# Ten of 22 adjacency row tiles are no longer stored split by the first product, but split again in layer 1's first run

### What does this kernel compute?

```python
# layer 0
deg = adj.sum(axis=1, keepdims=True) + 1.0
neigh = adj @ features / deg
data = jnp.concatenate([features, neigh], axis=-1)
return data @ W.T
...
# layer 1, A is the adjacency matrix scaled by its row sums
h1 = x @ W1 + b1
n1 = _layernorm(jax.nn.relu(A @ h1) + h1, g1, be1)
h2 = n1 @ W2 + b2
n2 = _layernorm(jax.nn.relu(A @ h2) + n1, g2, be2)
h3 = n2 @ W3 + b3
n3 = _layernorm(jax.nn.relu(A @ h3) + n2, g3, be3)
...
# layer 2 keeps the 700 largest entries of a row; the kernel counts the positive entries of each row for it
```

### What does the change do?

`STAGED` holds the tiles 2, 4, ..., 20. P0 no longer stores these ten. In P1's first run each is loaded whole in f32 from `adjT` into the seventh slot (`aslot(6)`), split by ScalarE (`high`) and VectorE (`low`) into its slot, used, and stored to `scratch` for runs two and three. `high(m + 4)` stands behind `raw(m)` in ScalarE's order, `low(m + 4)` at the end of VectorE's step m; the store of tile q and the raw load of tile q + 2 wait for the low half of q. The counts, which use the same slot, move to runs two and three: one every second step in place of every third.

```diff
--- before.py
+++ after.py
@@ -948,13 +948,15 @@
             s.wait(pool, "lo", t - 2)
             pool.memset(aslot(4 + t % 3)[:, :, NC - t * P:P], 0.0).then_inc(s["zp"], 1)
 
+        STAGED = list(range(2, KT - 1, 2))
+
         class P0:
 
 
             def __init__(self, flow):
                 self.rows = Rows(E0, 4 * D, ["router_b"])
                 self.st = Stage("seq", **{f"d{4 + u}": 16 * len(range(u, KT, 3)) for u in range(3)},
-                                **{f"w{u}": 16 * len(range(u, KT, 4)) for u in range(4)},
+                                **{f"w{u}": 16 * len([t for t in range(u, KT, 4) if t not in STAGED]) for u in range(4)},
                                 hi=KT, lo=KT, used=KT, ev=KT, ag=KT, le=KT, t=KT, zp=1, **Rows.totals())
                 self.flow = flow
                 self.done = [self.st.end(n) for n in ("sr0", "sr1", "sr2", "w0", "w1", "w2", "w3", "lg")]
@@ -974,7 +976,8 @@
                 s = self.st
                 for t in range(KT):
                     s.wait(sp, "lo", t + 1)
-                    sp.dma_start(scratch[t], pslot(t % 4)).then_inc(s[f"w{t % 4}"], 16)
+                    if t not in STAGED:
+                        sp.dma_start(scratch[t], pslot(t % 4)).then_inc(s[f"w{t % 4}"], 16)
                     if t + 3 < KT:
                         self.load(sp, t + 3)
 
@@ -1007,7 +1010,7 @@
                         s.wait(act, "zp", 1)
                     if t >= 4:
                         s.wait(act, "used", t - 3)
-                        s.wait(act, f"w{t % 4}", 16 * (t // 4))
+                        s.wait(act, f"w{t % 4}", 16 * len([z for z in range(t % 4, t, 4) if z not in STAGED]))
                     act.activation(pslot(t % 4)[:, 0], aslot(4 + t % 3), ACT.Copy).then_inc(s["hi"], 1)
 
                 for t in range(3):
@@ -1061,10 +1064,17 @@
 
 
 
+            @staticmethod
+            def landed(n):
+
+                return 16 * len([z for z in range(n % 6, n + 1, 6) if z not in STAGED])
+
             def __init__(self, flow, free, kept):
                 self.rows = Rows(E1, 6 * D, ["gate_b"])
                 T3 = 3 * KT
-                self.st = Stage("seq", **{f"d{u}": 16 * T3 // 6 for u in range(6)}, d6=16 * KT, cb=KT,
+                self.st = Stage("seq", **{f"d{u}": self.landed(T3 - 6 + u) for u in range(6)}, d6=16 * KT, cb=KT,
+                                r=16 * len(STAGED), hi=len(STAGED), lo=len(STAGED),
+                                **{f"w{u}": 16 * len(STAGED[u::3]) for u in range(3)},
                                 used=T3, e1=T3, ev=T3, ag=T3 + KT, le=T3 + KT, ny=2 * KT, xh=2 * KT, xl=2 * KT, mm=2 * KT,
                                 hh=2 * KT, hl=2 * KT, t=T3, dg=14, gm=4, gb=4, **Rows.totals())
                 self.flow, self.free, self.kept = flow, free, kept
@@ -1076,11 +1086,28 @@
             def sp(self, sp):
                 s = self.st
                 after(sp, self.free, self.kept)
+                def store(q):
+                    i = STAGED.index(q)
+                    s.wait(sp, "lo", i + 1)
+                    sp.dma_start(scratch[q], pslot(q % 6)).then_inc(s[f"w{i % 3}"], 16)
+
                 for n in range(3 * KT):
+                    if n - 2 in STAGED:
+                        store(n - 2)
+                    if n in STAGED:
+                        src = io["adjT"].rearrange("(k p) i -> p k i", p=P)[:, :, n * P:(n + 1) * P]
+                        sp.dma_start(aslot(6), src).then_inc(s["r"], 16)
+                        continue
                     s.wait(sp, "used", n - 5)
+                    if n - 6 in STAGED:
+                        i = STAGED.index(n - 6)
+                        s.wait(sp, f"w{i % 3}", 16 * (i // 3) + 16)
+                    if n == KT + 2:
+                        for u in range(3):
+                            s.wait(sp, f"w{u}", 16 * len(STAGED[u::3]))
                     sp.dma_start(pslot(n % 6), scratch[n % KT]).then_inc(s[f"d{n % 6}"], 16)
-                    if n % 3 == 2:
-                        c = n // 3
+                    if n > KT and (n - KT) % 2 == 1:
+                        c = (n - KT) // 2
                         s.wait(sp, "cb", c)
                         sp.dma_start(BIG[:, 6 * SLOT:7 * SLOT], io["adj"][c * P:(c + 1) * P, :]).then_inc(s["d6"], 16)
 
@@ -1119,7 +1146,10 @@
 
                 for n in range(T3):
                     p, t = n // KT, n % KT
-                    s.wait(pe, f"d{n % 6}", 16 * (n // 6) + 16)
+                    if n in STAGED:
+                        s.wait(pe, "lo", STAGED.index(n) + 1)
+                    else:
+                        s.wait(pe, f"d{n % 6}", self.landed(n))
                     s.wait(pe, "e1", n - 1)
                     pr, (h, l) = pslot(n % 6), self.H[p]
                     out = ps[:, n % 2, :]
@@ -1171,10 +1201,22 @@
                     act.activation(gbe[:, i, :, :].rearrange("p w n -> p (w n)"), ps[:, 5 + i, :], ACT.Copy).then_inc(s["gb"], 1)
                 s.wait(act, "gm", 4)
                 act.activation(bgh[:, :], ps[0:1, 4, 0:D], ACT.Copy).then_inc(s["gb"], 1)
+                def high(q):
+
+                    i = STAGED.index(q)
+                    s.wait(act, "r", 16 * i + 16)
+                    s.wait(act, "used", q - 5)
+                    if i >= 3:
+                        s.wait(act, f"w{i % 3}", 16 * (i // 3))
+                    act.activation(pslot(q % 6)[:, 0], aslot(6), ACT.Copy).then_inc(s["hi"], 1)
+
+                high(2)
                 for n in range(1, 3 * KT + 2):
                     m = n - 1
                     if m < 3 * KT:
                         raw(m)
+                    if m + 4 in STAGED:
+                        high(m + 4)
                     if m < 2 * KT:
                         if m % KT:
                             right(m - 1)
@@ -1231,6 +1273,12 @@
                     rows32 = BIG[:, 6 * SLOT:7 * SLOT]
                     v.tensor_scalar(rows32, rows32, 0.0, None, ALU.is_gt, ALU.add, accum_out=cnt[:, c:c + 1]).then_inc(s["cb"], 1)
 
+                def low(q):
+                    i = STAGED.index(q)
+                    s.wait(v, "hi", i + 1)
+                    v.tensor_tensor(pslot(q % 6)[:, 1], aslot(6), pslot(q % 6)[:, 0], ALU.subtract).then_inc(s["lo"], 1)
+
+                low(2)
                 for m in range(3 * KT):
                     t = m % KT
                     add(m)
@@ -1245,19 +1293,21 @@
                     op = norm(m, q)
                     if m < 2 * KT:
                         op.then_inc(s["ny"], 1)
-                        if m % 3 == 1:
-                            count(m // 3)
+                        if m >= KT and m % 2 == 0:
+                            count((m - KT) // 2)
                         s.wait(v, "xh", m + 1)
                         v.tensor_tensor(xt[:, m % 4, 2:4, :], ps[:, 2 + m % 2, 0:D].rearrange("p (f c) -> p f c", f=FT),
                                         xt[:, m % 4, 0:2, :], ALU.subtract).then_inc(s["xl"], 1)
                         if t == KT - 1:
                             right(m)
+                        if m + 4 in STAGED:
+                            low(m + 4)
                         continue
                     v.wait_ge(dv.sem, dv.inc(op))
                     v.wait_ge(dv.sem, dv.inc(v.tensor_tensor(x[:, t, :], x[:, t, :], nrow[:, t, :], ALU.add)))
                     statistics(v, s, t, t % 4)
-                    if m % 3 == 1:
-                        count(m // 3)
+                    if m % 2 == 0:
+                        count((m - KT) // 2)
                     s.wait(v, "le", 2 * KT + 2 * t + 2)
                     newton(v, t % 4, 1).then_inc(s["rs"], 1)
                     rows.low(v, s, t)
```

### What does the profiler show before the change?

The page is one execution under the profiler, slowest core; times in us unless marked ns, Lnnn a source line. Parts: engine busy times, 40 slices in busy tenths (PEclk is TensorE's granted clock), DMA queues, the critical chain, the costliest instruction groups (busy, mean ns, idle before and its releaser), DMA issues. The chain is left out here.

```text
span 2665.2 us, 46982 instructions
## 1 busy us (share of the span) xinstructions
PE 2076.9 (78%) x17062; PEld 1390.5 (52%) x17062; DVE 1572.6 (59%) x2950; ACT 1082.6 (41%) x2336; POOL 445.0 (17%) x464
## 2 busy tenths in 40 slices
PE   5899184899999999359955888369954899997597
PEld 3688152588888888246633667246742222222243
DVE  4666754454544566753356877543365899996633
ACT  5454264412121233345534666435643123233344
POOL 0000553000000000374420001534510000000200
PEclk9899597799999999679977899679966899998689
DMA  4899367055555565332233664422230432321000
GB/s 133 259 356 297 103 145 237 13 216 219 218 217 224 215 257 224 110 101 65 68 93 89 162 165 104 134 70 67 76 107 20 133 116 77 90 78 51 16 0 42
DMA packets 211970, 357.69 MB, mean 134 GB/s; under 512 B 18680, under 2 KB 165753, under 8 KB 197050
## 3 DMA queue, kind: packets, MB, share of 16 engines
q1 hardware_dynamic: 189118, 310.39, 34.7%
q0 software_dynamic: 13152, 35.93, 5.2%
q10 hardware_dynamic: 9504, 8.65, 1.0%
HBM read 291.81 MB, written 63.12 MB: 133 GB/s over the span
## 5 line engine op out<-in xcount | busy, mean ns | idle before, releaser
L882 PE MATMUL ps<-R,BIG 128*128 128x256 f16 (+1 forms) x1936 | 533.0, 275 | 23.1 <-DVE BIG L1358 13.4
L884 PE MATMUL ps<-R,BIG 128*128 128x256 f16 (+1 forms) x1936 | 529.2, 273 | 0.0
L883 PE MATMUL ps<-R,BIG 128*128 128x256 f16 x1936 | 529.1, 273 | 0.0
L1800 DVE TENSOR_TENSOR X<-X 128x512 f16<-128x512 f32 (+1 forms) x152 | 84.3, 555 | 313.7 <-ACT X L1781 282.6
L2266 PE MATMUL ps<-BIG 128*64 128x452 f32 x1056 | 233.8, 564 | 35.1 <-DVE BIG L2381 30.7
L882 PEld LDWEIGHTS ps<-R,BIG 128*128 128x128 f16 x1936 | 188.1, 97 | 58.6 <-DVE BIG L1358 13.7
L883 PEld LDWEIGHTS ps<-R,BIG 128*128 128x128 f16 x1936 | 190.6, 98 | 23.5
L884 PEld LDWEIGHTS ps<-R,BIG 128*128 128x128 f16 x1936 | 188.4, 97 | 26.5
L260 PE MATMUL ps<-X,BIG 128*128 128x128 f16 x904 | 186.8, 227 | 14.6 <-issue 10.0
L2381 DVE SCALAR_TENSOR_TENSOR BIG<-BIG 128x904 f32<-128x904 f32 x176 | 192.4, 1155 | 4.8 <-DVE BIG L2376 4.0
L262 PE MATMUL ps<-X,BIG 128*128 128x128 f16 x904 | 187.3, 227 | 0.1
(11 more groups left out here) (347 smaller groups left out, 4517.2 us busy)
## 6 DMA issues: line engine op xcount, KB each, us to landing
BIG<-adj_split SPq DMA_DIRECT2D x66, 1408.0 KB, 12.7
BIG<-in_adjT SPq DMA_DIRECT2D x42, 1408.0 KB, 11.1
adj_split<-BIG SPq DMA_DIRECT2D x22, 1408.0 KB
BIG<-in_adj SPq DMA_DIRECT2D x22, 1408.0 KB, 6.0
BIG<-in_adjT SPq DMA_DIRECT2D x66, 452.0 KB, 3.3
BIG<-in_f SPq DMA_DIRECT2D x88, 256.0 KB, 3.0
BIG<-expert_out SPq DMA_DIRECT2D x44, 256.0 KB, 2.8
rows_split<-row ACTq DMA_DIRECT2D x66, 128.0 KB, 3.8
```

The source lines that it names most:

```text
L882: pe.matmul(out[:, 0:n], pr[:, 0, k, :], h[:, k, 0:n], start=start, stop=False)
L883: pe.matmul(out[:, 0:D], pr[:, 0, k, :], l[:, k, 0:D], start=False, stop=False)
L884: return pe.matmul(out[:, 0:n], pr[:, 1, k, :], h[:, k, 0:n], start=False, stop=stop)
```

### What were the times without the change?

| | |
|---|---|
| median of 3 runs | 2688.4 us (2686.99 to 2692.57) |
| the profiled execution | 2667.37 us, its span 2665.2 us |
| TensorE (PE) busy over the span | 2076.9 us (78%) |
| VectorE (DVE) busy | 1572.6 us (59%) |
| ScalarE (ACT) busy | 1082.6 us (41%) |
| moved by DMA | 357.69 MB, mean 134 GB/s |
| stores of split tiles | x22, 1408.0 KB each |
| loads of split tiles in P1 | x66, 1408.0 KB each, 12.7 us to landing |

### Faster or slower?

The edit cost 1.5% of the run time.

| | before | changed |
|---|---|---|
| median | 2688.74 us (2686.99 to 2692.57, 4 runs) | 2728.72 us (2726.09 to 2732.63, 4 runs) |
| ratio, 95% interval | | 1.0148 (1.013 to 1.0166) |
| profiled execution, its span | 2667.37 us, 2665.2 us | 2730.47 us, 2728.6 us |

The change makes the kernel 40 us slower. The two profiled executions are 63 us apart, because that of before lay some 20 us under its own median; the table by stage finds 20.5 us of them behind layer 1, and the five other traces agree on that part within 8 us (see the last table of the experiments), so they are taken for no effect of the change. So the comparison goes by stages, each measured from one instruction to another: the 22 reads of a product's degree column for the first product, and the 66 starts of ScalarE's `raw` for layer 1.

The account below looks back on a forecast made before the run. It took layer 1's first run to be held by the closed chain through one raw buffer, about 20 us against 17.9 for two tiles. Sum: -12 - 5 + 3 + 17 + 17 = +20 us, so 2708 us, range 2684 to 2735.

Parts of the forecast that it names:

- start stall: Start of layer 1's first run: ScalarE sits on tile 4's late load with row 0 unfinished; TensorE stands about 17 us.
- TensorE unable to run ahead: Layer 1's first run: TensorE needs the previous tile's normalized row in mid-tile, so it can't run ahead; no separate size.
- Its rival, raw loads landing in 6 us: Layer 1's first run: chain fits into two tiles, only a short start stall, 2680 us; chance of faster 0.17.
- Rounds of the chain over the raw buffer: Layer 1's first run: chain needs about 20 us against 17.9 for two tiles; 8 rounds cost 17 us.
- First product, with ten stores fewer: First product: ten stores fewer give back most of TensorE's waits for ScalarE and VectorE, about 12 us.
- Counts: Layer 1: counts leaving the first run gain 5 us; coming closer together later loses 3 us.

Follow-up runs that it names:

- run 1: Not a follow-up kernel: layer 1's first run over the tiles, from ScalarE's `raw` 0 to `raw` 22; 194.6 us before, 233.0 us in the changed kernel.

### Why the time rose, and where the prediction was off

**The main cause.** In layer 1's first run over the tiles ten of them are loaded whole, in f32, through one raw buffer and split there: ScalarE copies the high half, VectorE subtracts for the low half. The load of the next can start only when VectorE has finished the low half of the last, and ScalarE waits for that load ahead of the square root of the row block that TensorE needs, normalized, in the middle of its next tile. That run went from 194.6 to 233.0 us. When the raw tiles were loaded into rotating slots, ahead of time, with all the work and traffic kept, it took 201.4 us, and the whole kernel 2701.9 us in place of 2728.7. With one buffer, but ScalarE's copy moved to the end of its step, the run took 209.0 us and the kernel 2708.3 us.

Run 1 without counts or staging takes 188.1 us (the kernel before with the counts moved away). So staging costs 44.9 us there: 31.5 us by waiting for the one buffer, and 13.4 us that stay with rotating slots, where the copy of 2.55 us still stands ahead of the root. Against that the shorter first product gives back 8.5 us, and moving the counts costs 3.4 us net: 44.9 - 8.5 + 3.4 = 39.8 us, close to the measured 40 us.

**What the prediction (2708 us, range 2684 to 2735) had right.** Slower, and by this mechanism: the chain over the one raw buffer, the start stall, TensorE unable to run ahead. The measured 2728.7 us lie in the range, but the rise of 40 us is twice the 20 us that the terms gave. Its rival, raw loads landing in 6 us, did not come: over eight rounds ScalarE could copy 10.3 to 12.0 us after the issue.

**Term by term.** The step that failed most is the size of the rounds.

- Rounds of the chain over the raw buffer, 17 us forecast, 29.4 measured. Both sides of the subtraction were off, and their shares are about equal. The chain was put at 20 us: the eight rounds took 165.8 us by the starts of `raw` (ScalarE's read of a finished product, once a tile), 20.7 each (20.9 by VectorE's low halves), which makes 6 of the 12 us. The load had been taken at 9 to 10 us and took 11.1 in the mean. The other 7 us are what the chain was set against, 17.9 us for two tiles. That came from 19 tiles in a window of 170 us; by the starts of `raw` two tiles took 17.7 us with counts, and 2 x 8.52 = 17.04 us without. The same sum took the counts out of this run and credited 5 us for it, so their gain was counted twice.
- First product, with ten stores fewer, -12 us forecast, -8.5 measured. With all 22 stores put back it took 177.1 us in place of 169.1. The step that missed took most of two waits as recoverable: the weight loads' for ScalarE (13.9 us) and the transposes' for VectorE (3.5 us). The first fell to 4.3 us, a gain of 9.6; the second did not change (3.3 us with all stores and without the ten). Weight loads overlap matmuls, and the matmuls' own wait for ScalarE fell by less, from 9.4 us to 3.6.
- Start stall, while tile 2 is split and tile 4's load has to follow, 17 us forecast, 15.6 measured between the first two reads of a product: 24.12 us in place of 8.52. Another 2.4 us lie ahead of the first of them, by the copy for tile 2, so 18.0 us in all; the size was right within 1 us, if the 2.4 us are counted.
- Counts, -5 us in run one and +3 us in the two later runs forecast; with the counts alone moved, -6.5 in run one, and +2.9 and +7.0 in runs two and three. What failed is the 3 us, for which no working was given. In runs one and two a count lengthens a step from some 8.5 to 9.47 us. In run three, where VectorE has a second round of statistics, one count in three gives steps of 7.32, 7.82 and 10.01 us (8.4 in the mean), and one in two gives 7.32 and 10.01 (8.7).
- The errors add up: 12.4 + 3.5 - 1.4 - 1.5 + 6.9 = 19.9 us (rounds, first product, start, counts in run one, counts later), what was missing.

Part of the rounds' loss went by way of TensorE's clock. In three of the eight rounds TensorE ran at its lower level for a while after the stall. Windows of the changed kernel around the stall of 4.44 us at 620 us, and those around the stalls of 2.31 us at 641 and 2.82 us at 683 us (granted clock is the third figure from the end):

```profile
611.00:616.00 5.00, 4.66 (x43) 3.88 (x41) 1.03 (x3) 1.38 (x2) 0.00 (x0) 1.00 1.10 377
616.00:619.00 3.00, 0.00 (x0) 0.00 (x0) 0.89 (x4) 2.39 (x4) 0.00 (x0) 1.00 0.04 15
619.00:626.00 7.00, 5.90 (x37) 4.26 (x38) 4.40 (x5) 0.44 (x2) 0.00 (x0) 0.76 0.14 51
...
634.00:647.00 13.00, 10.69 (x81) 8.36 (x80) 6.33 (x11) 4.16 (x6) 0.00 (x0) 0.87 0.34 133
676.00:688.00 12.00, 9.18 (x71) 7.16 (x69) 6.32 (x11) 3.79 (x6) 0.00 (x0) 0.86 0.42 150
```

```profile
620.81 0.32 PE L883 MATMUL ps<-R,BIG 128*128 128x256 f16 x1
620.92 0.42 PE L884 MATMUL ps<-R,BIG 128*128 128x256 f16 x1
621.14 0.42 PE L882 MATMUL ps<-R,BIG 128*128 128x256 f16 x1
```

Matmuls start 0.11 us apart up to 620.92 and 0.21 us apart from there: 2.4 GHz, then 1.2. The same spacing of 0.21 us shows from 641.80 and from 683.50 us on, and not in the other five rounds. In those five a step lost 0.22 or 0.23 us more than TensorE's idle time at the transposition; in the three it lost 1.88, 1.87 and 1.53 us more (the longest: 14.84 - 8.52 = 6.3 us for a stall of 4.4). So of the 29.4 us, 23.0 are idle time at the transposition, 1.8 us (some 0.22 a round) come with every stall, and about 4.6 us go with the lower clock. Whether TensorE would have stood idle for these 4.6 us too at full clock, waiting for the chain, no run here separates.

What stays open: the whole kernel's gain from rotating slots (27 us by the medians, 31.5 in run 1) and its loss from the restored stores (12 us, 8.0 in their stage) differ from the stages by 4 us each. The part between the first product and layer 1 varies from 253.1 to 262.1 us over the six traces, in no order that fits the edits, so such remainders can't be attributed.

### What carries over to other kernels?

When work is moved into a stage that is bound elsewhere, follow one turn of the buffer it needs: emptied, issued, landed, and every instruction up to the next emptying. If that is longer than the stage's period, the stage takes the buffer's time: here 20.7 us for two tiles in place of 17.04. The Trainium skill, "Trainium Kernel Development and Optimization", section "Best Practices", advises a double buffer so that DMA overlaps compute; rotating a spare slot through the existing seven gave that here without more memory, and run 1 fell from 233.0 to 201.4 us.

In an engine that works in program order, a wait belongs behind the short operations that another engine needs next: the copy of the raw tile, moved to the end of ScalarE's step, was worth 24 us in run 1 (233.0 to 209.0). And the period that a new chain is set against must be that of the stage as it will be, without the work that the same change takes out.

### What did the runs show of the hardware?

Where nothing waits for DMA, like steps of a trace repeat within 0.02 us (8.52, 9.47, 7.32, 10.01 us), so the starts of one instruction, step by step, resolve effects of 1 us that the medians of whole runs (spread over 4 to 11 us) do not. A raw load of 1408 KB behind one store of the same size, on a queue that had been idle and with the load of a split tile issued right behind it, let ScalarE go on 10.3 to 12.0 us after its issue, not far under the 12.2 us of such a load in the first product, where the queue was at 100.8% of its engines' time.

The length of a stall alone did not say whether the clock's lower level would follow. In the eight rounds of run 1, with TensorE otherwise fully busy, it followed idle times of 4.44, 2.31 and 2.82 us, and did not follow those of 3.17, 3.14, 2.76, 2.67 and 1.72 us.
